# Row-layout split and DMA transposes for the later batches' two normalised inputs

### What is the reference?

```python
# x: (4, 1024, 1024) fp32
h = layernorm(x)
q, k, v = split_heads(h @ Wqk.T + bqk, h @ Wv.T + bv)      # 8 heads of 16
a = softmax(q @ k.T) / sqrt(128) @ v
x = x + layernorm(a @ Wo.T + bo)
h = layernorm(x)
r = mean|h[307:]| / mean|h[:307]|                # the first 307 rows of a batch against the others
s = softmax([h, r] @ gate_w + gate_b)                       # 3 experts; two are chosen per batch by row 0
y = sum over the two chosen experts e of weight_e * (act_e(h @ w1[e] + b1[e]) @ w2[e] + b2[e])
x = x + layernorm(y)                                        # act: tanh, gelu, silu
```

### What was edited?

For batches 1 to 3 the normalised tile stays in row layout. ScalarE writes the fp16 high part straight from the fp32 rows (normalising on the way), VectorE normalises the rows in place and subtracts the high part to get the low part, and then ScalarE issues two `dma_start_transpose` (high, low; 128x1024 fp16 each) that write xt or ht. TensorE waits for the semaphores x_turned and h_turned in place of front_lo and tail_lo. Each of the row buffers serves every second tile, so tile t waits for the transposes of tile t - 2. Batch 0 keeps the turns on TensorE. The |h| sums are taken from xres, the shift of x is computed in every batch, loads wait for other semaphores, and slots of BESIDE move.

```diff
@@ -144,24 +144,24 @@
     copies = [scores + 16 * u + 16 for u in range(UNITS)]
     pairs = {scores + i: i for i in range(PAIRS)}
     return Plan(
-        stats=table(front), norm=moved(front, lags[0]), turn=moved(front, lags[1]), high=moved(front, lags[2]),
-        low=moved(front, lags[3]), qk={k: ((n, 0, NPROD),) for n, k in enumerate(qk)}, qk_evac=moved(qk, 1),
+        stats=table(front), high=moved(front, lags[0]), norm=moved(front, lags[0]), low=moved(front, lags[1]),
+        turn=moved(front, lags[2]), qk={k: ((n, 0, NPROD),) for n, k in enumerate(qk)}, qk_evac=moved(qk, 1),
         v={k: tuple((u, 0, NPROD) for u in us) for k, us in v.items()}, v_evac=v,
         maxima={maxima + i: i for i in range(MAXIMA)}, join=table(joins), mturn=moved(joins, 1), mlow=moved(joins, 2),
         mstore=moved(joins, 3), scores=pairs, exps=pairs, values={scores + 2 * i + 2: i for i in range(STEPS)},
         copy=table(copies), back=moved(copies, 1), hout=moved(copies, 2), heads=table(heads),
         heads_high=table(heads), heads_low=table(heads), project=moved(heads, hlags[0]), y_evac=moved(heads, hlags[1]),
         y_fin=moved(heads, hlags[1]), y_norm=moved(heads, hlags[2]), resid=moved(heads, hlags[2]),
-        x1=moved(heads, hlags[3]), x1_fin=moved(heads, hlags[3]), hnorm=table(hidden), hturn=moved(hidden, glags[0]),
-        hhigh=moved(hidden, glags[1]), hlow=moved(hidden, glags[1]), habs=moved(hidden, glags[1]),
+        x1=moved(heads, hlags[3]), x1_fin=moved(heads, hlags[3]), hhigh=table(hidden), hnorm=table(hidden),
+        hlow=moved(hidden, glags[0]), habs=moved(hidden, glags[0]), hturn=moved(hidden, glags[1]),
         gate=moved(hidden, glags[2]), sums=sums, order=sums + 7, onward=onward)
 
 
 BARE = bare_plan()
-BESIDE = beside_plan(front=(2, 5, 8, 11, 18, 21, 24, 27), lags=(2, 4, 4, 5), qk=(17, 18, 33, 34),
+BESIDE = beside_plan(front=(0, 3, 6, 9, 16, 19, 22, 25), lags=(2, 3, 4), qk=(17, 18, 33, 34),
                      v={19: (0, 1), 20: (2, 3), 35: (4, 5), 36: (6, 7)}, maxima=40, scores=64,
-                     heads=(103, 110, 117, 124, 147, 151, 155, 159), hlags=(2, 3, 5, 6),
-                     hidden=(143, 147, 151, 155, 159, 163, 167, 171), glags=(2, 3, 5), sums=177, onward=182)
+                     heads=(105, 112, 118, 124, 147, 151, 155, 159), hlags=(2, 3, 5, 6),
+                     hidden=(143, 147, 151, 155, 159, 163, 167, 171), glags=(1, 2, 6), sums=178, onward=183)
 
 
 PLACE = ((4, 0, 1, 4), (0, 1, 2, 3))
...
@@ -222,6 +222,10 @@
     xn = at("xn", [P, 2, D], F32, r1 + 24 * kb)
     wo = at("wo", [P, 2, D], F16, r1 + 32 * kb)
     bo = at("bo", [P, D], F32, r1 + 36 * kb)
+    xrow = [at("xrow0_hi", [P, D], F16, r1 + 40 * kb), at("xrow0_lo", [P, D], F16, r1 + 46 * kb)]
+    xrow_odd = at("xrow1", [P, 2, D], F16, 149 * kb - 512)
+    hrow = at("hrow", [P, 2, 2, D], F16, r1 + 24 * kb)
+    habs = at("habs", [P, D], F16, r1 + 40 * kb)
 
     place = [201 * kb - 512]
 
...
@@ -417,14 +423,14 @@
     def score_bank(b, i):
         return PAIR[1] if b or i % 2 == 0 else PAIR[0]
 
     def probs_at(b, i):
         return p32[:, i % 2] if b else p32_0[:, i % 3]
 
     def x_tile(b, t):
         return xa[:, t % 3, :] if b else xa0[:, t, :]
+
+    def x_row(t, a):
+        return xrow_odd[:, a, :] if t % 2 else xrow[a][:]
 
     def x_half(b, half):
         return xt0 if b == 0 and half else xt
...
@@ -448,9 +454,10 @@
 
         def load_x(b, t):
             if t >= 3:
-                sp.wait_ge(front_tp, b * TT + t - 2)
+                sp.wait_ge(front_lo, b * TT + t - 2)
             else:
-                sp.wait_ge(tail_norm, b * TT)
+                sp.wait_ge(tail_norm if b == 1 else tail_lo, b * TT)
+                sp.wait_ge(abs_done, b * TT)
                 sp.wait_ge(x1_stored[t], b * 32)
             sp.dma_start(xa[:, t % 3, :], x_v[b, t]).then_inc(xa_landed[t % 3], 16)
 
...
@@ -784,8 +790,11 @@
                     pe.wait_ge(wqkv_in, b * 16)
                 elif n == 0:
                     pe.wait_ge(w_high, 1)
-                if n % 2 == 0:
-                    pe.wait_ge(front_lo, b * TT + 4 * half + 4)
+                if n % 2 == 0 and b:
+                    for t in range(4 * half, 4 * half + 4):
+                        pe.wait_ge(x_turned[t], b * 32)
+                elif n % 2 == 0:
+                    pe.wait_ge(front_lo, 4 * half + 4)
                 if n >= 2 and b:
                     pe.wait_ge(v_done, b * TT + n + 1)
                 elif n == 3:
...
@@ -928,22 +937,22 @@
                                      wo[:, w, k * BANK:(k + 1) * BANK], start=n == 0, stop=n == 2)
             last.then_inc(y_mm, 1)
 
-        def tail_tile(b, t):
-            pe.wait_ge(tail_norm, b * TT + t + 1)
-            if t == 0 and b:
-                pe.wait_ge(exp_done, (b + 1) * PAIRS)
-            elif b == 0 and t < 2:
+        def tail_tile(t):
+            pe.wait_ge(tail_norm, t + 1)
+            if t < 2:
                 pe.wait_ge(y_done, 3 + t)
             if t:
-                pe.wait_ge(tail_lo, b * TT + t)
-            bank = turn_bank(b, t)
-            dst = ps[:, bank:bank + 2, :].rearrange("p a (c q) -> p (a c) q", q=P)
+                pe.wait_ge(tail_lo, t)
+            dst = ps[:, EXPERT[0]:EXPERT[0] + 2, :].rearrange("p a (c q) -> p (a c) q", q=P)
             for c in range(DC):
                 last = pe.transpose(dst[:, c, :], xn[:, t % 2, c * P:(c + 1) * P], ident[:])
             last.then_inc(tail_tp, 1)
 
         def gate_tile(b, t):
-            pe.wait_ge(tail_lo, b * TT + t + 1)
+            if b:
+                pe.wait_ge(h_turned[t], b * 32)
+            else:
+                pe.wait_ge(tail_lo, t + 1)
             if t == 0:
                 pe.wait_ge(o_norm, b * 4 + 4)
             products = [(a, w, c) for a, w in THREE for c in range(DC)]
...
@@ -968,7 +977,11 @@
                 if g >= 2:
                     evacuated(pe, g - 2)
                 if layer == 0 and n == 0 and job % 2 == 0:
-                    pe.wait_ge(tail_lo, (job // 2 + 1) * TT)
+                    if job:
+                        for t in range(TT):
+                            pe.wait_ge(h_turned[t], job // 2 * 32)
+                    else:
+                        pe.wait_ge(tail_lo, TT)
                 if layer == 0 and n % 4 == 0:
                     q = n // 4
                     if q == 0:
...
-        def front_high(b, t):
-            act.wait_ge(front_tp, b * TT + t + 1)
-            if t == 0 and b:
-                act.wait_ge(gate_done, b)
-                act.wait_ge(x1_stored[3], b * 32)
-            if t == 4 and b:
-                act.wait_ge(v_mm, b * TT + 4)
+        def front_high(t):
+            act.wait_ge(front_tp, t + 1)
             bank = PAIR[t % 2]
             src = ps[:, bank:bank + 2, :].rearrange("p a (c q) -> p (a c) q", q=P)
-            nc.scalar.activation(x_half(b, t // 4)[0][:, :, t % 4 * P:(t % 4 + 1) * P], src, ACT.Copy
+            nc.scalar.activation(x_half(0, t // 4)[0][:, :, t % 4 * P:(t % 4 + 1) * P], src, ACT.Copy
                                  ).then_inc(front_hi, 1)
+
+        def row_high(b, t):
+            if t == 0:
+                act.wait_ge(gate_done, b)
+            if t >= 2:
+                act.wait_ge(x_turned[t - 2], b * 32)
+            normalise("x", b, t, x_row(t, 0), xa[:, t % 3, :]).then_inc(front_hi, 1)
 
         def qk_evac(b, n):
             if n == 0:
...
@@ -1119,29 +1134,56 @@
-        def tail_tile(b, t):
+        def tail_tile(t):
+            if t == 0:
+                act.wait_ge(x1_done, 1)
+                act.wait_ge(w_saved, 32)
+            elif t >= 2:
+                act.wait_ge(abs_done, t - 1)
+            normalise("x1", 0, t, xn[:, t % 2, :], xres[:, t % 4, :]).then_inc(tail_norm, 1)
+
+        def hrow_high(b, t):
             if t == 0:
                 act.wait_ge(x1_done, b * TT + 1)
-                if b:
-                    act.wait_ge(pv_done, (b + 1) * STEPS)
-                else:
-                    act.wait_ge(w_saved, 32)
+                act.wait_ge(pv_done, (b + 1) * STEPS)
             elif t >= 2:
-                act.wait_ge(abs_done, b * TT + t - 1)
-            normalise("x1", b, t, xn[:, t % 2, :], xres[:, t % 4, :]).then_inc(tail_norm, 1)
-
-        def tail_high(b, t):
-            act.wait_ge(tail_tp, b * TT + t + 1)
-            if t == 0 and b:
+                act.wait_ge(h_turned[t - 2], b * 32)
+            normalise("x1", b, t, hrow[:, t % 2, 0, :], xres[:, t % 4, :]).then_inc(tail_hi, 1)
+
+        def hrow_abs(b, t):
+            act.wait_ge(tail_norm, b * TT + t + 1)
+            if t == 0:
+                act.wait_ge(ot_done, (b + 1) * UNITS)
+            else:
+                act.wait_ge(abs_done, b * TT + t)
+            nc.scalar.activation(habs[:], xres[:, t % 4, :], ACT.Abs, accum_out=asum[:, t:t + 1]).then_inc(abs_done, 1)
+
+        def turn_x(b, t):
+            act.wait_ge(front_lo, b * TT + t + 1)
```

(132 more changed lines are left out.)

### What does the profiler show before the change?

One profiled execution on the slowest core, in us unless ns is written; L12 is line 12 of the kernel. 1 busy time (PEld: TensorE's weight loads), 2 busy tenths in 40 slices (PEclk: granted clock), 3 DMA queues, 4 the chain that ended last, 5 costly groups with the idle time before them and its releaser, 6 DMA issues.

```text
span 2058.3 us, 27120 instructions
## 1 busy us (share of the span) xinstructions
PE 1935.0 (94%) x10944; PEld 843.0 (41%) x10944; DVE 961.6 (47%) x1494; ACT 732.4 (36%) x892; POOL 495.3 (24%) x582
## 2 busy tenths in 40 slices
PE   6678389899999999999999999999999999999998
PEld 4213245333334545533334555533333544444443
DVE  6676644465433554375532654366543353121122
ACT  4168322224453523224454523213454432211211
POOL 7676687200021520000011431000012241000013
PEclk9899599999999999999999999999999999999999
DMA  6762585611222564112122355212121344112323
GB/s 233 255 240 104 205 294 200 221 63 62 75 100 93 177 223 148 67 70 74 63 100 95 123 186 211 63 74 87 69 93 73 123 154 174 63 61 82 143 80 125
DMA packets 93336, 264.88 MB, mean 129 GB/s; under 512 B 11280, under 2 KB 47376, under 8 KB 84496
## 3 DMA queue, kind: packets, MB, share of 16 engines
q1 hardware_dynamic: 93200, 263.06, 35.7%
HBM read 181.10 MB, written 81.92 MB: 128 GB/s over the span
## 4 chain that ended last, share of the span: by engine, by line
PE 78%; DVE 7%; POOL 4%; DMA 4%; ACT 2%; issue 2%; SPq 2%; POOLq 0%; DVEq 0%; ACTq 0%
PE ps L996 29%; PE ps L1007 28%; PE ps L887 6%; PE ps L798 4%; PE ps L873 3%; PE ps L839 3%; POOL xres L704 1%; DVE mpart L1301 1%; PE ps L927 1%; PE ps L814 1%; DMA wst<-in_w 1%; PE ps L942 1%; PE ps L777 1%; DVE mpart L1297 1%; DMA scr_qk<-qks 1%
## 5 line engine op out<-in xcount | busy, mean ns | idle before, releaser
L1007 PE MATMUL ps<-wring,hid 128*128 128x512 f16 x3072 | 701.9, 381 | 6.8 <-DMA wring<-scr_w 6.8
L996 PE MATMUL ps<-ht,wring 128*128 128x512 f16 x3072 | 698.8, 382 | 6.4 <-DMA wring<-scr_w 6.4
L996 PEld LDWEIGHTS ps<-ht,wring 128*128 128x128 f16 x3072 | 294.4, 98 | 384.9 <-issue 60.8
L1007 PEld LDWEIGHTS ps<-wring,hid 128*128 128x128 f16 x3072 | 287.6, 98 | 391.9 <-issue 79.0
L1104 ACT ACTIVATE p<-ps 128x1024 f32<-128x1024 f32 x256 | 259.1, 1026 | 332.5 <-PE ps L873 331.9
L1297 DVE TENSOR_REDUCE mpart<-ps 128x2 f32<-128x1024 f32 x214 | 261.4, 1225 | 202.9 <-PE ps L839 202.1
L1442 DVE TENSOR_TENSOR hid<-act,hid 128x512 f16<-128x512 f32 x128 | 100.0, 781 | 348.7 <-ACT hid L1156 348.3
L1155 ACT ACTIVATE act<-ps,b 128x512 f32<-128x512 f32 x128 | 87.9, 686 | 352.4 <-PE ps L996 352.4
L691 POOL TENSOR_TENSOR vare_y<-mv_y,eps 128x1 f32<-128x1 f32 x32 | 6.1, 192 | 710.8 <-DVE mv_y L1251 710.8
L1461 DVE SCALAR_TENSOR_TENSOR zt<-ps,tvs,zt 128x512 f32<-128x512 f32 x128 | 95.3, 745 | 172.3 <-PE ps L1007 172.3
L887 PE MATMUL ps<-p,v 128*32 128x512 f32 x1024 | 137.0, 608 | 1.2 <-ACT p L1104 1.0
(11 more groups left out here) (140 smaller groups left out, 1581.1 us busy)
## 6 DMA issues: line engine op xcount, KB each, us to landing
wring<-scr_w SPq DMA_DIRECT2D x64, 1024.0 KB, 5.7
scr_w<-wso SPq DMA_DIRECT2D x36, 512.0 KB, 6.5
xa<-in_x SPq DMA_DIRECT2D x32, 512.0 KB, 4.4
xres<-in_x SPq DMA_DIRECT2D x32, 512.0 KB, 4.1
scr_x<-xres SPq DMA_DIRECT2D x32, 512.0 KB, 2.6
scr_z<-zt SPq DMA_DIRECT2D x32, 512.0 KB, 2.9
zt<-scr_z SPq DMA_DIRECT2D x32, 512.0 KB, 4.0
x1b<-scr_x SPq DMA_DIRECT2D x32, 512.0 KB, 3.8
```

What stands on the lines that cost most here:

```text
L996: last = pe.matmul(dst, wring[:, slot, c, w, f % 2 * P:(f % 2 + 1) * P], ht[a][:, c, half * BANK:(half + 1) * BANK], start=third == 0 and ...
L1007: last = pe.matmul(dst, hid[a][:, c, t * P:(t + 1) * P], wring[:, 2 * dh:2 * dh + 2, c, w, :], start=c == 0 and i == 0, stop=c == DC - 1 a ...
```

### How long did it take before?

| | before |
|---|---|
| median of 3 runs | 2061.8 us (2061.07 to 2067.63) |
| profiled execution | 2060.01 us, span 2058.3 us |
| PE busy | 1935.0 us (94%) |
| DVE, ACT, POOL busy | 961.6, 732.4, 495.3 us |
| mean granted TensorE clock | 0.978 |
| DMA, queue q1 | 263.06 MB, 35.7% of 16 engines |
| chain that ended last | PE 78%, DVE 7%, POOL 4%, DMA 4% |

### Faster or slower?

Run time went up by 4.1%.

The changed kernel takes 2146.9 us (median of 4 runs, 2142.03 to 2159.13) against 2063.6 us (median of 4) before: the ratio is 1.0408 (95% interval 1.0373 to 1.0442), 4% slower. The profiled execution has a span of 2147.8 us against 2058.3 us, at a mean granted TensorE clock of 0.953 against 0.978.

The account below looks back on a forecast made before the run. TensorE was taken to set the time where a later batch's attention runs beside the experts. From 2061.8 us, 41.8 for turns and 3 of idle time went off, 8 for waits came on: 2025 us, range 2014 to 2054.

Parts of the forecast that it names:

- What leaves TensorE: Inputs of attention and experts, batches 1 to 3: 48 tiles of fp32 turns at 0.87 us leave TensorE's chain, 41.8 us.
- The 3 us of idle time: TensorE's idle time before the tail's turns and router's products, 8.8 + 13.8 us, two thirds in batches 1 to 3: 3 go.
- ScalarE and VectorE keep about the same passes: Normalising both inputs: one normalisation and one high part become one ScalarE and one VectorE pass; half their time is free.
- The landing of a pair: Two transposes per row tile have 6.9 us to land; at 8 to 9 us, qk and router stalls cost 6 to 8.
- the forecast's premise that TensorE sets the time: Later batch's attention beside the experts: TensorE busy 97 to 100 of every 100 us, so removed work comes off one for one.
- The way to the other side that was named: Transposing transfers over 12 us a pair delay expert evacuations at 48 tiles and weight reloads: about 2080 us; slower 0.10.

### Why was the prediction wrong?

Forecast were 2025 us (2014 to 2054) and a chance of 0.85 of faster. Measured were 2146.9 us, 4.1% slower. The main cause is that ScalarE issues the transposes, on a queue of its own: with the same transposes in the same slots issued by SyncE the kernel took 2059.5 us, 0.3% less than before the change (ratio 0.9971, interval 0.9951 to 0.9992). That is 87 of the 122 us between forecast and measurement; the other 34 us, by which even that kernel missed 2025 us, are only in part explained (below).

- **What leaves TensorE: right, but it wasn't kept.** 48 tiles at 0.87 us, 41.8 us, did go from TensorE's queue. They bring time only as long as nothing that TensorE waits for comes later, and something did: its idle time rose by 101 us, and its busy time fell by 11.4 us only, at a mean granted clock of 0.953 in place of 0.978. The 3 us of idle time that the forecast took off besides were misread: it put two thirds of 22.6 us before the tail's turns and the router's products in batches 1 to 3, but the trace before has only 9.3 us of it there, all at the router. That wait grew to 18.9 us.
- **"ScalarE and VectorE keep about the same passes": the step that failed.** The forecast counted ScalarE's passes and its half of free time, and put the 96 issues at nothing. An issue of a transpose holds ScalarE for 1.25 us at the least, about 2 us in the mean and 15 us for a pair at the worst, 191 us in all, and none of it shows as busy time. ScalarE's queue also holds `act` and `hid`, the two passes that free the PSUM bank of an expert group, and TensorE waited 50.1 us for them. A tile of the attention's input x went at the start of batch 2 from 6.05 us, all of it TensorE's own work, to 8.1 us. With the transposes on SyncE and ScalarE kept busy at the same places for nearly as long (168 us), the kernel took 2086.4 us: this hold is worth 27 us.
- **The landing of a pair: mis-sized, and the forecast had no collision.** The forecast gave a pair 8 to 9 us and 6 to 8 us of waits in all. By its own terms, two stalls of qk and one of the router in each of three batches at 2 us, that is 18 us, not 8; the sum would have been 2035 us. Single transposes did land in 5.0 to 6.1 us in the median, but those that counted were the last before qk, the product with the query and key weights, and they landed beside transfers that SyncE had let go within a microsecond or two: 14.8 us after the issue in batch 2, 26.8 us in batch 1. TensorE waited 47.8 us for x and 18.9 us for the router's input. When SyncE held the weights back until the fourth tile had landed, the kernel took 2109.2 us; when it let nothing go while one of x's pairs was under way, 2101.0 us. So 35 to 45 us of the loss come from bulk loads going beside the pairs on another queue. The waits for x are for the most part not a matter of transposing: plain copies of the same bytes on ScalarE's queue still left 31.1 of the 47.8 us.
- **How the parts add up.** From 2146.9 us, keeping the loads away takes about 45 us, and the bare hold is 27 us of what is left above 2059.5 us. The remaining 15 us (18 by the ratios) were not taken apart. A longer hold in all is not the reason: with SyncE's loads held back during x's pairs the 96 issues held ScalarE for 164 us, and the work put in their place in the other run for 168 us. The candidates are late landings: in the run with the loads held back TensorE waited 16.8 us at the router, where nothing was held back, and 8.0 us for x; with SyncE issuing and ScalarE kept busy it was 9.6 and 3.3 us.
- **Why even the better issuer gives only 0.3%: open in part.** From the router's last product in one batch to that in the next, the kernel with SyncE issuing took 4.8 and 5.4 us less than before in batches 2 and 3, where the 16 turns that went are 13.9 us, and 11.8 us more in batch 1. In batches 2 and 3 one of the first four tiles of x took 7.05 us, longer than the 6.05 us with the turns on TensorE. The chain shows a ring: ScalarE's high part, `act`, `hid`, VectorE's `hid` low part, x's low part, the next tile's statistics, GpSimd's three small steps, and ScalarE's next high part. In the new plan a tile's low part stands in the slot of the next tile's statistics. What the ring costs isn't shown by a run: with the statistics moved ahead it was still 6.8 us and the time the same. In batch 1 the forecast's premise that TensorE sets the time didn't hold: before the change it was busy for only 40.2 of the 51.6 us from the router's last product to the first product with the query and key weights, while the splitting of the weights still ran. With SyncE issuing, 14.9 of the 21.7 us that TensorE waited for `hid` fell in that batch; no run took it apart.
- **The way to the other side that was named** had 2080 us, with pairs of over 12 us and ScalarE waiting for the row buffer of two tiles back, which would delay the experts' evacuations. Slow pairs were there before qk and the evacuations were delayed, but at the start of batch 2 it wasn't by that wait: ScalarE stood at the issue itself.

The Trainium skill (DMA: Bandwidth & Descriptors, section "Issuing engines are not separate DMA queues") says that DMAs of all issuing engines run on the same 16 DMA engines and interleave. The runs with SyncE holding its loads back agree (2109.2 and 2101.0 us in place of 2146.9). The next sentence there calls the sequencer's time for an issue "usually small relative to the DMA itself"; here the measurement decides: 1.25 us at the least of a landing of 5.0 us in the median, and ScalarE's `act` and `hid` stood behind it.

### What carries over to other kernels?

The busy share of an engine says nothing of what a DMA issue costs it: before an issue is put on a compute engine, ask what stands behind it in that engine's order, and count at least the 0.6 us (plain) or 1.25 us (transpose) measured here for each. A short transfer that someone waits for and a bulk load that nobody needs yet should not leave from two queues at the same moment; put them in one queue in the order of need, or hold the bulk load back with a wait on the short one's semaphore. A slot number doesn't order a queue that has no wait of its own in that slot.

### What did the runs show of the hardware?

- A transpose of 128x1024 fp16 held ScalarE, which issued it, for 1.25 us at the least, one of 128x128 for 1.11 us, and a plain copy of 256 KB for 0.60 us. SyncE was held as long (1.23 us at the least), but no evacuation is queued there.
- An issue can be much longer: ScalarE's two transposes took 15.28 us to issue in a stretch of 16 us, and a store of SyncE in the same stretch 14.84 us. The packets' time was 1.15 of that of the 16 engines there (0.79 in the 62 us before batch 2's qk, where pairs took 3.7 to 4.5 us). Full DMA engines can be the reason, or two queues issuing at once; no run separated them.
- For the same 25.2 MB in nearly as many packets (101376 and 99840), transposes took 7.9% of 16 engines over 2147.8 us and plain copies 5.7% over 2090.2 us: 170 against 119 us, or 148 against 211 GB/s while the packets ran, both beside other transfers.
- GpSimd's 128x1 addition took 1.06 us in place of 0.19 us while VectorE's subtraction with two SBUF inputs ran, in the kernel with the statistics moved ahead (1.13 us from its start to that of GpSimd's next step, in place of 0.27). The Trainium skill (SBUF — State Buffer, section "Who interferes with whom") says that such a VectorE instruction contends with a GpSimd instruction that reads SBUF; this trace agrees.
